# Longer clears between the second groups' sorts, none between result scatters, in a two-layer expert and attention kernel

## The diff under test

The clears between the DMAs of sorts 1 and 3 (36 of them) take 512 columns of float32, for which the scratch tiles become twice as wide. The clears before the 92 scatters are gone. The wait of each clear on the one before the last stays.

```diff
@@ -129,7 +129,7 @@
         slot_xT = [sb(f"slot_xT{i}", [P, P]) for i in range(2)]
         hT_a, hT_b = ([sb(f"hT_{h}{i}", [P, 2 * P]) for i in range(2)] for h in "ab")
         fill = sb("fill", [P, ROW])
-        scratch = [sb(f"scratch{i}", [P, 256]) for i in range(2)]
+        scratch = [sb(f"scratch{i}", [P, 512]) for i in range(2)]
 
         decay_sb = sb("decay_sb", [P, HEADS * P])
         const_sb = sb("const_sb", [P, CONST_W])
@@ -360,11 +360,11 @@
 
             pauses = [0]
 
-            def pause():
+            def pause(columns):
 
                 k = pauses[0]
                 wait(pool, paused, k - 1)
-                pool.memset(scratch[k % 2][:, :], 0.0).then_inc(paused, 1)
+                pool.memset(scratch[k % 2][:, 0:columns], 0.0).then_inc(paused, 1)
                 pauses[0] += 1
 
             def sort_rows(u):
@@ -376,7 +376,7 @@
                 pool.wait_ge(slots_filled[u], 16)
                 for t in range(unit.tiles):
                     if u % GROUPS == 1:
-                        pause()
+                        pause(512)
                     pool.indirect_dma_start(
                         slots_in[u], bass.IndirectOffsetOnAxis(ap=slot_of[u][:, t:t + 1], axis=0),
                         row_of(unit.first + t), None).then_inc(rows_sorted[u], 16)
```

## The computation

```python
def _L0_ffn_ref(x, Wr, br, W1, b1, W2, b2):
    xf = x.reshape(-1, D)
    logits = xf @ Wr.T + br
    expert_idx = jnp.argmax(logits, axis=-1)                    # 8 experts, each token goes to one
    h = jax.nn.relu(jnp.einsum('td,efd->etf', xf, W1) + b1[:, None, :])
    y = jnp.einsum('etf,edf->etd', h, W2) + b2[:, None, :]
    return y[expert_idx, jnp.arange(xf.shape[0])].reshape(B, S, D)

x = x + 0.5 * _L0_ffn_ref(_layernorm(x), ...)
x = x + _L0_attn_ref(_layernorm(x), ...)    # decayed linear attention, 16 heads, chunks of 128, gated
x = x + 0.5 * _L0_ffn_ref(_layernorm(x), ...)
```

## The kernel as it stood

| | before |
|---|---|
| time, median of 3 (lowest to highest) | 477.0 us (475.54 to 478.99) |
| the profiled execution's own time | 479.32 us |
| its span in the trace | 477.5 us |
| mean granted clock of TensorE, share of full speed | 0.851 |
| busy: PE, DVE, ACT, POOL | 377.4, 352.1, 193.8, 285.0 us |

### Its profile

The page is one execution under the profiler, slowest core; times in us unless marked ns, Lnnn a source line. Parts: engine busy times, 40 slices in busy tenths (PEclk is TensorE's granted clock), DMA queues, the critical chain, the costliest instruction groups (busy, mean ns, idle before and its releaser), DMA issues. The chain is left out here.

```text
span 477.5 us, 10421 instructions
## 1 busy us (share of the span) xinstructions
PE 377.4 (79%) x2474; PEld 332.9 (70%) x2474; DVE 352.1 (74%) x1064; ACT 193.8 (41%) x590; POOL 285.0 (60%) x374
## 2 busy tenths in 40 slices
PE   5694799999996689596878979657499875199993
PEld 2683699999984466575666867545399865199992
DVE  3936477777771899999999998989558675067771
ACT  1270355555535133336263635502245523045550
POOL 1047888888853674655827382647314048888874
PEclk9555699999998798888979797868569998589997
DMA  8991787767833910000000000001355441376740
GB/s 246 293 333 59 230 242 214 214 200 208 245 114 74 299 28 0 1 1 0 1 0 3 0 2 0 1 12 57 102 158 155 125 124 60 108 228 193 214 152 1
DMA packets 54217, 56.07 MB, mean 117 GB/s; under 512 B 6828, under 2 KB 39881, under 8 KB 53904
## 3 DMA queue, kind: packets, MB, share of 16 engines
q1 hardware_dynamic: 48736, 45.85, 33.4%
q0 software_dynamic: 4992, 8.94, 5.2%
q10 hardware_dynamic: 432, 0.63, 0.4%
HBM read 39.69 MB, written 17.53 MB: 120 GB/s over the span
## 5 line engine op out<-in xcount | busy, mean ns | idle before, releaser
L1006 PE MATMUL bank<-slot_xT,w_ring 128*128 128x128 f32 x736 | 104.7, 286 | 22.5 <-issue 14.9
L1006 PEld LDWEIGHTS bank<-slot_xT,w_ring 128*128 128x128 f32 x736 | 95.3, 201 | 24.5 <-issue 19.5
L380 POOL DMA_INDIRECT slots_in<-rows,slot_of x64 | 62.1, 971 | 47.0 <-DVE slot_of L739 32.8
L272 POOL TENSOR_TENSOR outer_all<-qkv 128x512 f32<-128x512 f32 x60 | 63.8, 1102 | 32.0 <-ACT qkv L509 32.0
L1064 PE MATMUL bank<-outer_all,decay_sb 128*128 128x256 f32 x256 | 76.3, 427 | 8.2 <-DVE outer_all L272 4.5
L780 DVE TENSOR_SCALAR hT_b<-bank,b_cur 128x128 f32<-128x128 f32 x184 | 55.6, 344 | 23.3 <-PE bank L1006 22.6
L481 ACT ACTIVATE hT_a<-bank,b_cur 128x128 f32<-128x128 f32 x184 | 57.6, 364 | 35.4 <-PE bank L1006 33.9
L1064 PEld LDWEIGHTS bank<-outer_all,decay_sb 128*128 128x128 f32 x256 | 52.2, 214 | 27.7 <-issue 10.7
L367 POOL MEMSET scratch<- 128x256 f32 x128 | 42.1, 329 | 44.8 <-DVE ring L787 26.0
L824 DVE TENSOR_REDUCE o_in<-qS 128x64 f32<-128x512 f32 x64 | 68.0, 1071 | 0.0
L1016 PE MATMUL bank<-w_sb,hT_a 128*128 x368 | 60.1, 287 | 4.1 <-ACT hT_a L481 2.3
(11 more groups left out here) (116 smaller groups left out, 542.5 us busy)
## 6 DMA issues: line engine op xcount, KB each, us to landing
w_ring<-in_w1t SPq DMA_DIRECT2D x92, 256.0 KB
ring<-slots_in SPq DMA_DIRECT2D x92, 72.0 KB
slots_in<-fill SPq DMA_DIRECT2D x2, 1656.0 KB, 13.5
rows<-in_x SPq DMA_DIRECT2D x8, 256.0 KB, 6.4
w_sb<-in_w2t SPq DMA_DIRECT2D x1, 2048.0 KB, 10.2
rows<-x SPq DMA_DIRECT2D x8, 256.0 KB, 5.2
slots_in<-fill SPq DMA_DIRECT2D x1, 1944.0 KB, 14.9
slots_in<-fill SPq DMA_DIRECT2D x1, 1368.0 KB, 8.7
```

What stands on the lines that cost most here:

```text
L272: return eng.tensor_tensor(u_.rearrange("p (h d e) -> p h d e", d=HD, e=HD), k_.rearrange("p (h d) e -> p h d e", d=HD), v_, ALU.mult)
L380: pool.indirect_dma_start(slots_in[u], bass.IndirectOffsetOnAxis(ap=slot_of[u][:, t:t + 1], axis=0), row_of(unit.first + t), None).then_in ...
L1006: last = mm(to[:, f * P:(f + 1) * P], w1_ring[G % W1_BUFS][:, (2 * half + f) * P:(2 * half + f + 1) * P], slot_xT[G % 2][:, :], start=True ...
```

## Forecast, written ahead of the run

The prediction took GpSimd's sort 3 to decide when TensorE, otherwise full, starts the second layer's second group. Its terms, 4.5 + 2.6 - 0.6 = +6.5 us, gave 483.5 us; it predicted 483.3, range 479.5 to 486.5.

## Measured

Slower: a run takes 0.62% more time than it did.

| | before | changed |
|---|---|---|
| median (lowest to highest), 16 runs each | 477.41 us (475.22 to 482.38) | 480.37 us (477.85 to 484.47) |
| the profiled execution's own time | 479.32 us | 479.26 us |
| its span in the trace | 477.5 us | 477.5 us |
| granted clock, mean | 0.851 | 0.851 |
| busy: PE, DVE, ACT, POOL | 377.4, 352.1, 193.8, 285.0 us | 377.4, 348.9, 193.9, 263.0 us |

The ratio is 1.0062, with a 95% interval of 1.0037 to 1.0087: 3.0 us slower, between 1.8 and 4.2. The forecast was 483.3 us, with a range of 479.5 to 486.5 and a chance of 0.71 for more than 1% slower; 0.6% was measured.

The account below looks back on a forecast made before the run.

Parts of the forecast that it names:

- three terms of the sum: Whole kernel: +4.5 us for sort 3, +2.6 us for a first-layer stall, -0.6 us at the end.
- every microsecond added to this sort moves the end: Second layer: TensorE idles 14.88 us until sort 3's rows land, then is full, so added sort time moves the end.
- The clear, 0.28 us longer, 4.5 us for 16: Sort 3, second layer: each doubled clear takes 0.28 us more, so 16 add 4.5 us, all on the path.
- small fixed part: Sort clears: doubling adds at most the 0.31 us of one clear; less a small fixed part, 0.28 us.
- A stall of 2.6 us in the first layer: First layer, 17th tile: 20 longer clears of sort 1 add 5.6 us; beyond the slack, 2.6 us stalls TensorE.
- the load that waits for the sort: First layer: sort 1's end releases its first row load at 77.40, which holds back the weight load at 78.45.
- slack of 3 us: First layer: the weights land near 81.2 and the 17th tile's product starts at 84.23, about 3 us of slack.
- 0.6 us off the end: Kernel's end: removing the last scatter's clear, about 0.31 us with a further 0.43 idle, takes off about 0.6 us.
- The other 91 scatters' clears buy nothing: Both layers: most scatters trail finished tiles and the ring has room, so removing their clears gains nothing.
- its own rival: Expert passes: clears and VectorE disturb each other; 92 fewer save 9 us, ending near 475 us; no separate chance given.

## Looking back

### Why the direction was right and the size was not

The forecast was 6.3 us slower than the 477.0 then known (its sum came to 6.5), and the kernel became 3.0 us slower. The 480.4 us lie inside the range, near its lower end. That is owed to the width of the range as much as to the account: of the three terms of the sum one was right in its mechanism, and the other two came to about nothing. **The cause of the measured outcome is the 16 longer clears in the second sort of the second layer (sort 3)**, for whose end TensorE waits: it is idle for 14.88 us before the first product of that group, and for 18.07 in the changed kernel. With that sort's 16 clears alone made longer the kernel took 480.84 us, 3.4 us more than before (1.9 to 4.9). With those clears removed from the changed kernel it took 474.98, 2.3 less than before (1.1 to 3.4). The stretch from the start of that sort to TensorE's first product of the group shows it without the rest of the kernel. A column gives the length of a clear in this sort:

| kernel | clear | stretch | TensorE idle before the product |
|---|---|---|---|
| before | 256 columns | 28.83 us | 14.88 us |
| only the first layer's sort clears longer | 256 | 28.93 | 14.99 |
| only the scatters' clears removed | 256 | 28.96 | 15.02 |
| only the first layer's scatter clears removed | 256 | 28.90 | 14.96 |
| only the second layer's scatter clears removed | 256 | 28.96 | 15.00 |
| changed | 512 | 32.02 | 18.07 |
| only this sort's clears longer | 512 | 32.31 | 18.38 |
| changed, this sort without clears | none | 25.66 | 12.29 |

The eight traces fall into three steps about 3.2 us apart, by this sort's clears alone, whatever the other clears do. The profile names no releaser for TensorE's wait (`<-issue`); that it hangs on this sort is what the table shows.

Point by point:

- **That every microsecond added to this sort moves the end** held, by the table and the times.
- **The clear, 0.28 us longer, 4.5 us for 16.** The mechanism was right and the term too large: a clear went from 0.33 to 0.54 us, so 0.21 longer, and 16 of them make 3.4 us. The forecast took off only a small fixed part of 0.31 us. From the two lengths, 0.21 us for 256 columns leaves 0.12 us that doesn't grow, more than a third of a short clear. The Trainium skill, in GPSIMD Engine Reference, § 3.1 Elementwise — side-by-side cycle accounting, gives GpSimd's elementwise loops with the smallest bodies, which its read and write ports limit, 1.03 cycles an element, at 1.2 GHz. If that holds for a clear, an estimate for 256 more columns is 0.22 us, and the trace agrees with its 0.21.
- **A stall of 2.6 us in the first layer.** This is the step that failed by the most. The forecast moved the load that waits for the sort by the whole of the added clears, 5.6 us; it moved by 2.5 (77.40 to 79.86 us). GpSimd issued the last DMA of that sort 3.9 us later (73.69 to 77.57), which is the mis-sized clear again. And before the change the loads waited 2.7 us beyond the end of that last instruction (74.66 to 77.40), after it only 1.3 (78.53 to 79.86). In all traces that tail was 2.7 to 3.0 us where this sort has short clears (five kernels) and 1.3 where it has long ones (three). So the landing moved by less than the issue; why the tail is shorter behind the slower sort was not tested. What remained, 2.5 us, was close to the slack of 3 us that the forecast had read rightly: from the tile before to the one that needs the late weights TensorE took 0.7 us longer, not 2.6. Nothing of it was left at the layer's end. With only this sort's clears longer, the first layer's last result was 0.02 us later than before, and in the changed kernel it was 0.95 us earlier (147.49 to 146.54). The reload of the rest of the layer's results, which waits for its last scatters, is issued as follows, before the change, after it, and with only this sort's clears longer:

```profile
150.74 2.59 SPq L322 DMA_DIRECT2D rows<-x  x5
```

```profile
149.79 2.59 SPq L322 DMA_DIRECT2D rows<-x  x5
```

```profile
150.76 2.59 SPq L322 DMA_DIRECT2D rows<-x  x5
```

  With only this sort's clears longer the kernel took 477.98 us, 0.6 more than before with an interval from 1.1 less to 2.2 more. That run bounds the time loosely; that the stall did not reach the end of the layer, the traces show.
- **0.6 us off the end**, for the last scatter's clear. This failed too. The last tile is finished at 470.38 us before and 470.33 after, and the scatter starts at 471.18 and 471.12, 0.8 us later in both:

The last tile and the last scatter, timeline of the kernel before:

```profile
470.09 0.29 DVE L787 SCALAR_TENSOR_TENSOR ring<-bank,ring 128x128 f32<-128x128 f32 x1 [1.43 <-PE bank L1016]
470.44 0.32 POOL L367 MEMSET scratch<- 128x256 f32 x1
471.18 0.97 POOL L391 DMA_INDIRECT out_x<-ring  x1 [0.43 <-issue]
```

And of the changed kernel:

```profile
470.04 0.29 DVE L786 SCALAR_TENSOR_TENSOR ring<-bank,ring 128x128 f32<-128x128 f32 x1 [1.43 <-PE bank L1015]
471.12 0.97 POOL L390 DMA_INDIRECT out_x<-ring  x1 [0.75 <-DVE ring L786]
```

  The clear was 0.32 us of those 0.8 and cost none of them. Idle plus clear before the DMA is 0.75 us with it and without it, so it ran inside a delay that the scatter has anyway.
- **The other 91 scatters' clears buy nothing.** With the scatters' clears alone removed the kernel took 475.26 us, 1.6 less than before (0.1 to 3.1). With those of only the first or only the second layer removed, it took 1.2 less (2.9 less to 0.5 more) and 0.5 less (1.9 less to 0.9 more). The forecast may have been wrong here too, by half a microsecond to one and a half; that would be the weak form of its own rival, in which clears and VectorE disturb each other. The 9 us that it gave the rival are excluded.

The disturbance itself is in the rows. VectorE's normalisation of a tile, in the last group (420 to 470 us), in the kernel before:

```profile
L765 DVE TENSOR_SCALAR slot_n<-ring 128x128 f32<-128x128 f32 x23 | 9.7, 420 | 0.0
```

in the changed kernel:

```profile
L764 DVE TENSOR_SCALAR slot_n<-ring 128x128 f32<-128x128 f32 x23 | 8.3, 363 | 0.0
```

and with only the scatters' clears removed:

```profile
L764 DVE TENSOR_SCALAR slot_n<-ring 128x128 f32<-128x128 f32 x22 | 7.6, 347 | 0.0
```

One instruction is 57 to 73 ns shorter without the clears. But TensorE is busy for 49.1 of those 50 us before and for 49.2 in the changed kernel, so most of VectorE's gain is hidden: from the group's first product to the start of its last result it takes 54.12 us before and 53.41 after. Over the eight traces it was 53.3 to 54.1 with the second layer's scatter clears there and 53.1 to 53.4 without. The means of four traces each are 0.5 us apart, which is less than the traces with the clears differ among themselves. In the first layer the reload after the last scatters was issued at 150.6 to 150.8 us with that layer's scatter clears and at 149.8 to 151.2 without, 0.2 us earlier in the mean. So an estimate from the traces is a gain of some 0.5 to 0.7 us, at the small end of the interval around 1.6. The Trainium skill, in SBUF — State Buffer, § Who interferes with whom, says that VectorE's `tensor_scalar` in its two-port mode and a GpSimd instruction exclude each other from a shared pair of ports for a whole instruction. The longer normalisations fit that rule; that the ports were the cause was not tested by itself.

The sum with the measured terms: 3.4 for the last sort, 0 to 0.6 for the first layer, 0 for the end, and -1.6 to 0 for the scatters make 1.8 to 4.0 us; 3.0 were measured. The changed kernel without clears in the last sort puts this sum to a second test: -3.2 for that sort with the same other terms makes 2.6 to 4.8 us less than before, and 2.3 (1.1 to 3.4) were measured. Only a small net gain from the scatters fits both.

What stays open: how much the scatters' clears cost, and in which layer; and whether the first layer's longer clears cost a part of a microsecond or more, which the times allow and the traces don't show. And sort 3 began at 384.61 us in the changed kernel's trace and at 387.14 in that of before. With only sort 3's clears longer, which changes nothing ahead of it, it began at 385.75, and without clears in sort 3, which shares the earlier parts with the changed kernel, at 387.43. So that start differs by 1.4 and 2.8 us between executions with the same work ahead of it, and the 2.5 us are not credited to the change. The largest part of the spread lies where no kernel was edited: from the reload after the first layer to the start of sort 2, the attention, the eight traces took 165.7 to 168.1 us.

### What to carry to other kernels

Added work on a helping engine costs its full length where the busiest engine waits for the end of its sequence, and little where it trails that engine. So look for the stretch in which the busiest engine is idle, and count the changed instructions there first: here 16 of the 36 longer clears. Where a release is delayed, compare its landing and not only its issue, since the landing may move by less. And a small instruction ahead of a DMA may sit inside a delay that the DMA has anyway, as that before the last scatter did, so that taking it away gives nothing.

### What the runs showed of the hardware

- A clear by GpSimd of 256 float32 columns on 128 partitions took 0.33 us and one of 512 columns 0.54.
- Indirect DMAs issued back to back start every 1.27 us, with 0.96 busy and 0.30 idle; with a clear of 0.33 us between them every 1.46. The idle time shrank to 0.16, so the clear cost 0.19 us of the cadence, less than its length, and the whole of the longer one's extra 0.21 came on top.
- The last scatter, which had to wait for its tile, started 0.8 us after the tile was finished, whether or not a clear of 0.32 us stood between.
